# The hidden rows of the expert tiles are transposed by DMAs of SyncE's queue, and the second product runs two tiles behind the first

**Profile.** One profiled execution on the slowest core, in us unless ns is written; L12 is line 12 of the kernel. 1 busy time (PEld: TensorE's weight loads), 2 busy tenths in 40 slices (PEclk: granted clock), 3 DMA queues, 4 the chain that ended last, 5 costly groups with the idle time before them and its releaser, 6 DMA issues.

```text
span 517.4 us, 7947 instructions
## 1 busy us (share of the span) xinstructions
PE 382.3 (74%) x2313; PEld 251.4 (49%) x2314; DVE 303.1 (59%) x527; ACT 186.5 (36%) x302; POOL 203.5 (39%) x216
## 2 busy tenths in 40 slices
PE   0336456756664974441789999999999999999981
PEld 0234443644343543230455656666666666666650
DVE  4698999899999779858668542222222322222220
ACT  0334154234314535434155633333333333333320
POOL 2430565184347421401124554544444444444321
PEclk9999759886896887675699999999999999999997
DMA  6916514731541162690766645444444455444333
GB/s 247 427 67 257 201 41 163 243 125 41 185 180 41 46 219 73 260 348 6 243 208 180 139 74 99 82 81 81 84 82 86 80 87 90 84 82 87 69 42 41
DMA packets 19313, 68.15 MB, mean 132 GB/s; under 512 B 2464, under 2 KB 2464, under 8 KB 15200
## 3 DMA queue, kind: packets, MB, share of 16 engines
q0 software_dynamic: 8736, 20.45, 22.0%
q1 hardware_dynamic: 6864, 40.13, 20.8%
q10 hardware_dynamic: 3696, 7.34, 3.7%
HBM read 49.04 MB, written 18.87 MB: 131 GB/s over the span
## 4 chain that ended last, share of the span: by engine, by line
PE 51%; DVE 25%; issue 10%; POOL 6%; DMA 3%; ACT 2%; POOLq 0%; ACTq 0%; DVEq 0%
PE pH L1284 24%; PE pY L1301 13%; DVE w_lo L473 5%; PE pA L1268 3%; POOL w_hi L384 2%; PE pA L1060 2%; POOL w_hi L363 2%; PE pB L1170 2%; PE pB L1292 2%; PE pY L1177 2%; DVE r_st L643 1%; DVE xn L523 1%; DVE xn L499 1%; PE pB L1060 1%; DVE ax L505 1%
## 5 line engine op out<-in xcount | busy, mean ns | idle before, releaser
L1284 PE MATMUL pH<-w_hi,first_space 128*128 x624 | 148.4, 317 | 4.0 <-DVE first_space L823 4.0
L1284 PE MATMUL pH<-w_lo,first_space 128*128 x312 | 98.6, 316 | 0.0
L1284 PEld LDWEIGHTS pH<-w_hi,first_space 128*128 128x128 f16 x624 | 61.6, 99 | 36.9 <-issue 5.8
L1301 PE MATMUL pY<-w_hi,first_space 128*128 x234 | 76.0, 379 | 1.5 <-DVE first_space L834 1.5
L829 DVE SCALAR_TENSOR_TENSOR csc_bc<-pH,first_space 128x352 f32<-128x352 f32 x39 | 20.4, 524 | 93.7 <-ACT first_space L1012 93.7
L432 POOL DMA_INDIRECT rows<-x_in,turn_ix x33 | 56.4, 1708 | 17.4 <-issue 17.4
L834 DVE TENSOR_TENSOR first_space<-pB,first_space 128x384 f16<-128x384 f32 x39 | 21.7, 558 | 64.2 <-ACT first_space L1016 64.2
L1012 ACT ACTIVATE first_space<-pH 128x352 f32<-128x352 f32 x39 | 18.1, 463 | 106.4 <-PE pH L1284 102.1
L1060 PE MATMUL pA<-ident,xn 128*128 128x128 f32 x128 | 26.2, 374 | 33.1 <-DVE xn L536 19.5
L1022 ACT ACTIVATE x_in<-pY,y_tmp 128x512 f32<-128x512 f32 x39 | 26.8, 687 | 56.3 <-PE pY L1301 56.3
L1301 PE MATMUL pY<-w_lo,first_space 128*128 x117 | 44.4, 379 | 0.0
(11 more groups left out here) (190 smaller groups left out, 654.5 us busy)
## 6 DMA issues: line engine op xcount, KB each, us to landing
w_stage<-wexp SPq DMA_DIRECT2D x12, 1088.0 KB, 6.8
x_in<-x_t SPq DMA_DIRECT2D x4, 1024.0 KB, 9.3
w_hi<-w_turned SPq DMA_DIRECT2D x4, 1024.0 KB, 6.2
w_hi<-w_t SPq DMA_DIRECT2D x4, 1024.0 KB, 4.8
w_hi<-x_t SPq DMA_DIRECT2D x4, 1024.0 KB, 5.3
rows<-w_hi ACTq DMA_DIRECT2D x4, 1024.0 KB, 4.5
xn_rows<-w_lo ACTq DMA_DIRECT2D x3, 1024.0 KB, 6.7
w_hi<-wexp SPq DMA_DIRECT2D x2, 1088.0 KB, 6.0
```

Source lines behind the costliest of these rows:

```text
L1284: last = pe.matmul(pH[part][:, 0:H], xs[:, k, :], weights(ws, e, lo, lo + H), start=(k == 0 and m == 0), stop=(k == KD - 1 and m == 2))
L1301: last = pe.matmul(pY[0][:, :], hs[:, k, :], weights(ws, e, lo, lo + D), start=(k == 0 and m == 0), stop=(k == KH - 1 and m == 2))
```

**Timings so far.**

- median of three runs: 521.84 us
- profiled execution: 519.52 us, span 517.4 us
- granted TensorE clock, mean of the span: 0.895
- PE busy: 382.3 us (74%)
- VectorE busy: 303.1 us (59%)
- ScalarE busy: 186.5 us (36%)
- GpSimd busy: 203.5 us (39%)
- hidden rows' transposes, line 1292: 2% of the chain that ended last
- TensorE busy from 340 to 500 us: 160.0 of 160 us, clock 1.00

**Reference program.**

```python
x = x + tanh(g_xattn[0]) * _L0_xattn_ref(_layernorm(x), fside_BxS2xS2_0, ctx_1024)
x = x + tanh(g_ffn[0]) * _L0_ffn_ref(_layernorm(x), Wg, W1, W2, W3)

def _L0_xattn_ref(x, gate_up_weight, down_weight):     # per batch of 4; [512, 512] each
    h = smooth_quant_linear(x, gate_up_weight)          # int8 quantised product
    gate, up = split(h, 2)
    return smooth_quant_linear(silu(gate) * up, down_weight)

def _L0_ffn_ref(x, Wg, W1, W2, W3):                     # 2048 rows, D = 512, E = 8 experts, H = 352
    topk_s, topk_i = top_k(einsum('btd,ed->bte', x, Wg), 2)
    w = one-hot weights of the two experts, from softmax(topk_s)
    for e in range(8):
        h = silu(x @ W1[e].T) * (x @ W2[e].T)
        y = y + w[..., e] * (h @ W3[e].T)
    return y
```

**Change tried.**

`h` is no longer transposed by TensorE. VectorE writes it in f32 as before; ScalarE copies it to a high f16 part and VectorE writes the low one, both untransposed in SBUF, side by side (128 x 768 f16). One `dma_start_transpose` of SyncE's queue per tile turns both parts, from one of three buffers into one of three (`hT`). `down` reads `hT` and runs two tiles behind `up` (before: one), and so does the weighing. The loads of the weights of experts 6 and 7 now stand between the transposing DMAs of tiles 0 and 1, and 2 and 3, in SyncE's order.

```diff
+            for t in range(NT):
+                if t == 1:
+                    load_w(E - 2)
+                if t == 3:
+                    load_w(E - 1)
+                sp.wait_ge(s["h_lo_s"], t + 1)
+                if t >= XG:
+                    sp.wait_ge(s["down"], t - XG + 1)
+                sp.dma_start_transpose(hT[t % XG], h_parts[t % XG]).then_inc(hT_s[t % XG], 16)
...
-            def tile(t, more=True):
+            def tile(t, j, more=True):
                 v.wait_ge(s["gate_s_s"], t + 1)
-                wait(v, "pTt", t)
-                v.scalar_tensor_tensor(out=h[:, 0:H], in0=pH[1][:, 0:H], scalar=1.0 / WSCALE, in1=gate_s[:, :],
+                wait(v, "h_lo_s", t)
+                v.scalar_tensor_tensor(out=h, in0=pH[1][:, 0:H], scalar=1.0 / WSCALE, in1=gate_s[:, :],
                                        op0=ALU.mult, op1=ALU.mult).then_inc(s["h_ready"], 1)
                 if more:
                     low_x(t + 1)
                 v.wait_ge(s["h_hi_s"], t + 1)
-                v.tensor_tensor(h_lo[:, :, :].rearrange("p k m -> p (k m)"), pB[0][:, 0:HP],
-                                h_hi[:, :, :].rearrange("p k m -> p (k m)"), ALU.subtract).then_inc(s["h_lo_s"], 1)
+                v.tensor_tensor(h_parts[j][:, HP:HP + H], h, h_parts[j][:, 0:H], ALU.subtract).then_inc(s["h_lo_s"], 1)
...
-            def high_h(t):
-                act.wait_ge(s["pTt"], t + 1)
-                act.activation(h_hi[:, :, :].rearrange("p k m -> p (k m)"), pB[0][:, 0:HP], ACT.Copy).then_inc(s["h_hi_s"], 1)
+            def high_h(t, j, free):
+                act.wait_ge(s["h_ready"], t + 1)
+                if free is not None:
+                    act.wait_ge(hT_s[j], free)
+                act.activation(h_parts[j][:, 0:H], h, ACT.Copy).then_inc(s["h_hi_s"], 1)
...
                     gate(t)
                     high_x(t + 1)
-                    weigh(t - 1, j - 1, i * 16 if i else None)
-                    high_h(t)
+                    high_h(t, j % XG, None if isinstance(t, int) and t < XG else (i + j // XG) * 16)
+                    if not isinstance(t, int):
+                        weigh(t - LAG, (j - LAG) % XG, (i - (1 if j < LAG else 0)) * 16)
+                    elif t >= LAG:
+                        weigh(t - LAG, (j - LAG) % XG, (t - LAG) // XG * 16 if t - LAG >= XG else None)
...
-            def turn_h(t):
-                pe.wait_ge(s["h_ready"], t + 1)
-                wait(pe, "h_lo_s", t)
-                for k in range(KH):
-                    last = pe.transpose(pB[0][:, k * P:(k + 1) * P], h[:, k * P:(k + 1) * P], ident[:, :])
-                last.then_inc(s["pTt"], 1)
-
-            def down(t, e):
-                pe.wait_ge(s["h_lo_s"], t + 1)
+            def down(t, e, j, count):
+                pe.wait_ge(hT_s[j], count)
                 wait(pe, "y_ready", t)
                 for k in range(KH):
                     lo = WU + k * D
-                    for m, (hs, ws) in enumerate(((h_hi, w_hi), (h_hi, w_lo), (h_lo, w_hi))):
-                        last = pe.matmul(pY[0][:, :], hs[:, k, :], weights(ws, e, lo, lo + D),
+                    for m, (half, ws) in enumerate(((0, w_hi), (0, w_lo), (KH, w_hi))):
+                        last = pe.matmul(pY[0][:, :], hT[j][:, half + k, :], weights(ws, e, lo, lo + D),
                                          start=(k == 0 and m == 0), stop=(k == KH - 1 and m == 2))
                 last.then_inc(s["down"], 1)
...
                     up(t, expert(t))
                     turn_x(t + 1, (j + 1) % XG, (i + (j + 1) // XG + 1) * 16)
-                    down(t - 1, expert(t - 1))
-                    turn_h(t)
+                    if not isinstance(t, int):
+                        down(t - LAG, expert(t - LAG), (j - LAG) % XG, (i + (1 if j >= LAG else 0)) * 16)
+                    elif t >= LAG:
+                        down(t - LAG, expert(t - LAG), (j - LAG) % XG, ((t - LAG) // XG + 1) * 16)
```

More of the change, by code:

```diff
@@ L181, in build_program @@
         gate_s = wsc_bc[:, 0:H]
-        h = csc_bc[:, 0:HP]
-        h_hi = s_bc[:, :].bitcast(F16)[:, 0:HP].rearrange("p (k m) -> p k m", k=KH)
-        h_lo = s_bc[:, :].bitcast(F16)[:, HP:2 * HP].rearrange("p (k m) -> p k m", k=KH)
+        h = csc_bc[:, 0:H]
+        xq_flat = xqT[:, :, :].rearrange("p k m -> p (k m)").bitcast(F16)
+        h_parts = [xq_flat[:, 0:2 * HP], xq_flat[:, 2 * HP:4 * HP], s_bc[:, :].bitcast(F16)[:, 0:2 * HP]]
+        turned = [wqT[:, :, :].rearrange("p k d -> p (k d)").bitcast(F16)[:, KD * D - 2 * HP:KD * D],
+                  xn[:, 3, 0:HP].bitcast(F16), a_flat[:, 0:HP].bitcast(F16)]
+        hT = [m.rearrange("p (k m) -> p k m", m=P) for m in turned]
+        LAG = 2
         AHEAD = XG + 2
@@ L208, in build_program @@
             rt exp_s used_s prefix table idx_s te_s table_free
-            h_pad_s ix_s gather0 gather1 gather2 pXt x_hi_s x_lo_s up gate_s_s h_ready pTt h_hi_s h_lo_s down y_ready add0 add1 add2 init_s"""
+            h_pad_s ix_s gather0 gather1 gather2 pXt x_hi_s x_lo_s up gate_s_s h_ready h_hi_s h_lo_s hT0 hT1 hT2 down y_ready add0 add1 add2 init_s"""
         s = {k: sem(k) for k in names.split()}
@@ L214, in build_program @@
         added = [s["add0"], s["add1"], s["add2"]]
+        hT_s = [s["hT0"], s["hT1"], s["hT2"]]
         def wait(eng, name, count):
@@ L304, in _ @@
             sp.dma_start(xn2_rows[(B - 1) * S:B * S, :].rearrange("(t p) d -> p t d", p=P), xn2).then_inc(s["xn2_out_s"], 16)
-            for e in range(READY, E):
+            for e in range(READY, E - 2):
                 load_w(e)
+            for t in range(NT):
[7 more added lines that the diff above has]
+                sp.dma_start_transpose(hT[t % XG], h_parts[t % XG]).then_inc(hT_s[t % XG], 16)
             sp.wait_ge(s["x_out_s"], 16 * B)
@@ L736, in _ @@
             v.wait_ge(s["cscbc_s"], B)
-            v.memset(h[:, H:HP], 0.0).then_inc(s["h_pad_s"], 1)
+            for part in h_parts:
+                for half in range(2):
+                    v.memset(part[:, half * HP + H:(half + 1) * HP], 0.0).then_inc(s["h_pad_s"], 1)
             v.wait_ge(s["consts_a"], N_CONST)
@@ L842, in _ @@
             last.then_inc(s["table_free"], 1)
-            tile(0)
+            tile(0, 0)
             v.wait_ge(s["table"], 2)
@@ L849, in _ @@
             v.tensor_scalar(slot_w, slot_w, gates_t[:, 1:2], 1.0 / WSCALE, ALU.mult, ALU.mult).then_inc(s["idx_s"], 1)
-            for t in range(1, E - 1):
+            for t in range(1, PEELED * XG):
                 if t in LOW_BEFORE:
                     split_low(LOW_BEFORE[t])
[L853 to L856, removed]
+                tile(t, t % XG)
+            turns = (NT - 1) // XG
+            with v.Fori(PEELED, turns) as i:
+                for j in range(XG):
+                    tile(i * XG + j, j)
+            for t in range(turns * XG, NT):
+                tile(t, t % XG, more=t + 1 < NT)
         @block.scalar
@@ L1026, in _, with turn @@
             high_x(1)
-            high_h(0)
+            act.wait_ge(s["h_pad_s"], 2 * XG)
+            high_h(0, 0, None)
             act.wait_ge(s["idx_s"], 3)
             turns = NT // XG - 1
-            for i in range(PEELED):
+            def turn(i):
                 for j in range(1, XG + 1):
                     t = i * XG + j
-                    if t in HIGH_BEFORE:
+                    if isinstance(t, int) and t in HIGH_BEFORE:
                         split_high(HIGH_BEFORE[t])
@@ L1036, in _ @@
                     high_x(t + 1)
-                    weigh(t - 1, j - 1, i * 16 if i else None)
-                    high_h(t)
-            with act.Fori(PEELED, turns) as i:
[L1040 to L1045, removed]
+                    high_h(t, j % XG, None if isinstance(t, int) and t < XG else (i + j // XG) * 16)
[3 more added lines that the diff above has]
+                        weigh(t - LAG, (j - LAG) % XG, (t - LAG) // XG * 16 if t - LAG >= XG else None)
+            for i in range(PEELED):
+                turn(i)
+            with act.Fori(PEELED, turns) as i:
+                turn(i)
             for t in range(turns * XG + 1, NT):
@@ L1049, in _ @@
                     high_x(t + 1)
-                weigh(t - 1, (t - 1) % XG, turns * 16)
-                high_h(t)
-            weigh(NT - 1, (NT - 1) % XG, turns * 16)
+                high_h(t, t % XG, t // XG * 16)
+                weigh(t - LAG, (t - LAG) % XG, (t - LAG) // XG * 16)
+            for t in range(NT - LAG, NT):
+                weigh(t, t % XG, t // XG * 16)
         @block.tensor
@@ L1310, in _ @@
             pe.wait_ge(s["te_s"], 1)
-            pe.wait_ge(s["h_pad_s"], 1)
             pe.wait_ge(s["idx_s"], 1)
@@ L1320, in _ @@
             turn_x(1, 1, 16)
-            turn_h(0)
             turns = NT // XG - 1
@@ L1339, in _ @@
                     turn_x(t + 1, (t + 1) % XG, ((t + 1) // XG + 1) * 16)
-                down(t - 1, expert(t - 1))
-                turn_h(t)
```

(4 more changed lines are left out.)

**Effect.** Slower: a run takes 1.1% more time than it did.

The kernel after took 526.62 us (median of 20 runs), the kernel before 521.13 us in the same comparison. Slower by 1.06%: ratio 1.0106, 95% interval 1.0079 to 1.0133. Times are medians of all runs; ratios and their intervals compare the fast runs of both kernels alone, so they can differ a little from the quotient of two medians. The profiled execution took 527.55 us (before 519.52), its span 525.8 us (517.4).

What follows compares the result with a forecast made beforehand. The prediction took GpSimd's add loop, 6.11 us a tile, as the bound, above TensorE's 5.96 us. From 521.8 us it took 6 us for full-speed tiles and added 2 us at the end: about 518 us, range 509 to 540.

Steps and rivals of the forecast that it cites:

- early tiles win as much as they lose: First tiles: their gain equals what they lose behind the weight loads in SyncE's queue, so nothing net.
- The end: After the last tile: about 2 us worse, its transposing DMA, taken as 4.8 us long, lying open on the path.
- The step on GpSimd's loop: Full-speed tiles: GpSimd's one-add-at-a-time loop holds the period at about 6.11 us, winning 0.18 us a tile, 6 us.
- the 0.33 us that the chain showed: TensorE's tile: transposing the hidden rows takes 0.33 of 6.29 us; without it TensorE alone needs 5.96 us.
- the room that the forecast gave them: Transposing DMAs: hidden rows ready about 2.5 us after the first product, needed by the second two periods, 12 us, after it.
- The named way to the other side: Transposing DMAs lengthen each add's landing; 0.5 us more makes the loop 6.6 us, total 536 us; slower's chance 0.40.

**Why the prediction was wrong.**

The forecast was 518 us, 4 us faster: 6 us won in the full-speed tiles, nothing won or lost in the first ones, 2 us lost at the end. The kernel came out 5.5 us slower (526.62 against 521.13).

**Main cause.** The second product two tiles behind the first makes every add one tile later, and GpSimd's gathers stand behind the adds. With the lag alone, TensorE still transposing, the kernel took 530.64 us against 520.62 (ratio 1.018). With the transposing DMAs alone, at a lag of one, it took 518.71 us (ratio 0.994), and with both 526.62 us. The second tile of lag turned a small win into the measured loss, in two places: the first tiles and the end.

**The step that failed: "early tiles win as much as they lose".** They lost 10.3 us (72.1 us from tile 0 to tile 9, before 61.8). The forecast put this term at nothing without a row of the trace, and looked for weight loads in SyncE's queue only. It did not follow the lag to the add, and from the add to the gather behind it, though the order of both was in the text of the kernel: the gather of tile 5 went out at 282.97 instead of 270.19 us and TensorE sat idle 8.2 us for gathered rows. That the lead did it is shown from both sides: a tile more of lead in the kernel after took the first tiles back from 72.1 to 63.3 us; a tile less in the kernel before cost 5.1 us there and 6.3 us in all (526.95 us). The stops cost more than the waiting: behind them TensorE's granted clock fell to 0.51 for a while, about 4.7 us of slower instructions.

The lag alone lost 5.6 of the 10.3 us. The remainder lies in the step from tile 7 to tile 8 (10.87 us, with the lag alone 6.29), where TensorE waited 2.6 us for a second gather. The three kernels that had the transposing DMAs and all weight loads took 10.2 to 10.9 us for this step, those without transposing DMAs 6.3 us, so these DMAs have a part in it. But it is not late transposed rows, for which TensorE never waited at a lag of two. That gather took 5.69 us beside an add and a transposing DMA, median 4.4; no run separates what lengthened it. At a lag of one the transposing DMAs lost 7.6 us in the first tiles, by 12 us of waits for transposed rows, and without the loads of two experts' weights that net loss was gone (61.3 us). Weight loads in SyncE's queue, which the forecast did name, thus cost much at a lag of one.

**The end: right in sign, too small, and by another path.** Forecast were 2 us, for a transposing DMA on the open path; measured 4.95 us. In the kernel after nobody waited for the last transposing DMA, which landed in 2.8 us (with a lag of one the end was 1.7 us longer than before). The cause is again the lag: three second products follow the last first product, and their adds may not overlap, so the last one went out at 517.59 us, 5.2 us behind the one before, though its rows were ready at 513.1. The lag alone lost 5.2 us there.

**The step on GpSimd's loop failed, in the favourable direction.** The forecast read one interval of 6.11 us between index copies as a floor of the loop and gave only 0.18 us a tile. The period fell by 0.30 us, to 6.00 us on average (174.1 us for 29 tiles, 182.75 before), and 8.65 us were won, not 6. The floor stood in the trace of before: between 305 and 328 us, where every copy was released by a landing, copies were 5.6 to 5.8 us apart. Yet the loop is near the limit: with one more tile of gather lead every add waited for the one before, 5.97 us apart, and the end took 26.4 us instead of 21.0.

**What held.** TensorE's transposes cost exactly the 0.33 us that the chain showed, and TensorE's chain of one tile fell to 5.96 us. At a lag of two it never waited for transposed rows; they landed in 3.2 us (median) and 9.5 us at most, so the room that the forecast gave them was there.

**The named way to the other side** was longer landings of adds on busier engines. The result came out on that side by another way: adds landed in 4.8 us before and after, though the engines' share from 340 to 400 us went from 0.44 to 0.68. The Trainium skill, page "DMA: Bandwidth & Descriptors", section "Issuing engines are not separate DMA queues", says that transfers of all issuers run on the same 16 engines and interleave; the traces agree where much was in flight. Beside a weight load a gather took 9.2 us (median 4.4) and, at a lag of one, a transposing DMA 7.1 us (median 3.1). In the steady tiles the medians hardly grew.

**What to carry to other kernels.**

Before a pipeline stage is put further behind, list everything that is released by its output, and what is issued in order behind that: here add, then gather, and a prefetch distance counted from the delayed stage shrank by the lag. Count such a distance from the stage that frees the buffer, or deepen it together with the lag; here a tile more of it brought 522.87 us, no better than before. Better still, ask whether the lag is needed: with a lag of one the full-speed tiles were as fast (174.4 against 174.1 us for 29 tiles) and the kernel took 518.71 us. A serial chain (one add at a time, 5 to 6 us, beside a tile of 5.96 us) can hardly catch up a late start, and each tile of lag puts one more turn of it behind the last first product (5.2 us here). Take the floor of such a loop from a stretch where every turn is released by the landing, not from one interval.

**What the runs showed of the hardware that was not expected.**

One transposing DMA of 128 x 768 f16 (197 KB) became 800 packets, all under 512 bytes, 246 bytes on average. Queue q1's share rose from 20.8% of 517.4 us to 30.1% of 525.8 us, 50.7 us in 39 of them: 1.30 us of all 16 engines each, about 151 GB/s while they are busy (an estimate from these shares).

```profile
q1 hardware_dynamic: 38064, 47.80, 30.1%
```

The Trainium skill, page "Advanced Engine Details and Errata", section "X-Bar Transpose (TRN2)", expects 350 to 400 GB/s per core; the trace does not agree for this SBUF to SBUF shape, and the measurement decides. That the medians of other transfers hardly grew beside them was not expected either: adds 4.8 us both times, gathers 4.2 and 4.4 us.

The first add of the kernel after, issued at 279.03 us together with the 2.2 MB load of expert 7, landed after 12.2 us, and GpSimd's own issue instruction took 3.64 us there where most take 1.59 us. The long issue goes with VectorE's splitting of weights (`w_lo`), not with the load: in the kernel before without the loads of experts 6 and 7 the issues at 274.85, 284.15 and 297.98 us took 3.75, 3.59 and 3.59 us, each begun while VectorE ran this splitting, and the one at 291.79 us, outside it, took 1.59 us. No run separates what made the landing long.
